# One pipeline of 64 attention units for four samples, in place of two pipelines of 32

## What was changed

The two blocks become one block of 16 steps and 64 units for the four samples. Before the units stand only the norm of sample 0, the projections of its first three steps and its values, and 24 score tiles. Within the 16 units of a sample the queues also hold the norms, transposes and values of the next sample, one query and one key projection for the step three ahead, and the output projection, norm, feed-forward and last norm of the sample before. The outer and the first inner norm become one. The stacks are no longer staged through DRAM: 24 DMAs per step copy 32 rows of one lane each from SBUF to SBUF; before, a step had four DMAs out to DRAM and six back. The row maxima share the bank ring of the exponentials, the feed-forward's hidden tiles share the three slots of the attention weights, and the Gelu's table is loaded between units and the exponential's table again behind it. After the units stands the output projection and feed-forward of sample 3.

```diff
-        if narrow:
-            self.R = Ring([one(6)], self.sem("R_full"), self.sem("R_free"))
+        if narrow or self.kind == "self":
+            self.R = Ring([one(6 if narrow else 7)], self.sem("R_full"), self.sem("R_free"))
         if self.kind:
             self.S = Ring([one(5)], self.sem("S_full"), self.sem("S_free"))
+        if narrow or self.kind == "attention":
             self.N = Ring([one(7)], self.sem("N_full"), self.sem("N_free"))
-        else:
+        if not self.kind:
             self.S = Ring([one(5), one(7)], self.sem("S_full"), self.sem("S_free"))
         self.block = self.stack.enter_context(self.nc.Block())
         return self
...
-def block_self_half(core, h):
-
-    core.half(h)
-    with ExitStack() as mem, Block(core, "s1" + "ab"[h], "attention") as b:
...
+def block_self(core):
+
+
+    STEPS, UNITS, PER = 4 * PAIR, 16 * PAIR, 16
+    core.half(None)
+    scale = DH ** -0.5
+    with ExitStack() as mem, Block(core, "s1", "self") as b:
         sb = core.sb(mem, b.name + "_")
-        t = attention_tensors(core, sb, "self")
-        xo = sb("x_out", [P, HALF * NT, D])
-        outer = Norm(b, "outer", core.x, core.n)
-        first = Norm(b, "first", core.n, core.n)
-        norm = Norm(b, "norm", core.x1, core.n)
-        turn = Turn(b, "turn", norm)
-        col = lambda k: (lambda m: core.bias[:, k + m:k + m + 1])
-        att = Attention(b, "att", "self", t, DH ** -0.5, "a1q", col(0), "a1k", col(4))
-        tail = Tail(b, "a1", att, xo, 8)
-        last = Norm(b, "last", core.x1, core.n)
+        mx = sb("score_max", [P, 2, NT, 4])
+        nm = sb("neg_max", [P, NT, 4, 2], BF16)
+        p = sb("weights", [P, 3, 4, T])
+        rs = sb("inv_sums", [P, T])
+        sm = sb("sums", [P, T])
+        qs = sb("q_stack", [P, 3, 4, T], F32R)
+        ks = sb("k_stack", [P, 3, 4, T], F32R)
+        pm = sb("masked", [P, 2, 4, P])
+        vv = sb("v_self", [P, 2, NT, T])
+        ot = sb("heads_out", [P, 4, T])
+        xo = sb("x_out", [P, 2 * NT, D])
...
+        def place(i):
+
+            return i + sum(PER * u + 8 < i for u in range(1, PAIR))
+
+        def place_hidden(u):
+            return place(PER * (u + 1) + 8) + 1 if u < PAIR - 1 else UNITS + PAIR - 1
...
+        def stage(n, kind, part):
+            if n < 3:
+                return p[:, n, 2 * kind + part, :].bitcast(F32R)
+            return (core.nl4 if part else core.nh4)[:, 2 + kind, :]
+
+        def landed(eng, n, kinds=(0, 1)):
+            for kind in kinds:
+                eng.wait_ge((s_q, s_k)[kind][n % 3], 192 * (n // 3 + 1))
...
+        def pieces(i):
+
+            n, kt = divmod(i, 4)
+            n, first = (n + 1, 8 + 4 * kt) if kt < 2 else (n + 2, 4 * kt - 8)
+            return [(n, k // 4, k % 4) for k in range(first, first + 4)] if n < STEPS else []
...
+            def project(n, kind):
+                u, m = divmod(n, 4)
+                w = ("a1q", "a1k")[kind]
+                turn_ring(u).done(pe, ("turn", u))
+                bank = proj_ring(n).fill(pe, item(n, kind))
+                cut = m * P, m * P + P
+                three(bank, (core.W(w, 0, *cut), core.W(w, 1, *cut)), (nl, nh)).then_inc(proj_ring(n).full, 1)
...
+            def side(u, k):
+                if u + 1 < PAIR:
+                    if k == 4:
+                        turn(u + 1)
+                    if k in (8, 12):
+                        project_values(u + 1, k // 4 - 2)
+                    if k in (9, 13):
+                        project_values(u + 1, k // 4)
+                if k % 4 >= 2 and (k < 4 or u + 1 < PAIR):
+                    project(4 * u + 3 + k // 4, k % 2)
+                if u:
+                    if k == 3:
+                        out(u - 1)
+                    if k == 5:
+                        turn_out(u - 1)
+                    if k == 8:
+                        widen(u - 1)
+                    if k == 9:
+                        narrow(u - 1)
...
+            for i in range(UNITS):
+                todo = pieces(i)
+                after_gelus = i > PER and i % PER == 9
+                if after_gelus:
+                    for piece in todo:
+                        scores(piece)
+                    sums(i - 1)
+                    values(i - 1)
+                    todo = []
+                for lane in range(4):
+                    exps(i, lane)
+                    if todo:
+                        scores(todo[lane])
+                    if lane == 1 and i % 4 == 2 and i // 4 + 1 < STEPS:
+                        turn_max(i // 4 + 1)
+                    if lane == 1 and i and not after_gelus:
+                        sums(i - 1)
+                    if lane == 3 and i and not after_gelus:
+                        values(i - 1)
+                side(*divmod(i, PER))
...
+            def gelus(u):
+                slot_free(a, place_hidden(u))
+                for m in range(4):
+                    bank = b.A.read(a, ("li2", u, m))
+                    a.activation(hidden(u)[:, m, :], bank, ACT.Gelu, bias=core.bias[:, 8 + m:9 + m]).then_inc(b.A.free, 1)
...
+            def powers(u, k):
+                if u + 1 < PAIR:
+                    if k == 1:
+                        outer.gpsimd(g, u + 1)
+                    if k == 3:
+                        norm.gpsimd(g, u + 1)
+                if u:
+                    if k == 4:
+                        tail.gpsimd(g, u - 1)
+                    if k == 11:
+                        last.gpsimd(g, u - 1)
...
+            def mid(u, k):
+
+                if k == 5 and u + 1 < PAIR:
+                    lo(u + 1)
+                if k == 6 and u:
+                    out_lo(u - 1)
+                if k == 10 and u:
+                    narrow(u - 1)
+                if k % 4 == 3 and (k < 4 or u + 1 < PAIR):
+                    project(4 * u + 3 + k // 4, 0)
+                if k % 4 == 0 and (k == 4 or k > 4 and u + 1 < PAIR):
+                    project(4 * u + 2 + k // 4, 1)
+                if k == 0 and u:
+                    project(4 * u + 2, 1)
...
+            def side(u, k):
+                if u and k == 4:
+                    tail.apply(v, u - 1, xt, x_out(u - 1)).then_inc(s_tn, 1)
+                if u + 1 < PAIR:
+                    if k == 0:
+                        outer.vector(v, u + 1, x(u + 1))
+                    if k == 1:
+                        inner(u + 1)
+                    if k == 2:
+                        inner_stats(u + 1)
+                    if k == 3:
+                        norm.apply(v, u + 1, xn, x1(u + 1)).then_inc(s_n, 1)
+                    if k in (8, 12):
+                        project_values(u + 1, k // 4 - 2)
+                    if k in (9, 13):
+                        project_values(u + 1, k // 4)
                 if u:
-                    turn.vector(v, (0,))
-                norm.vector_stats(v, us=(u,))
-
-            for u in range(HALF):
-                outer.vector_stats(v, us=(u,))
-            outer.vector_apply(v, (0,))
-            first.vector_stats(v, outer, (0,))
-            outer.vector_apply(v, (1,))
-            to_norm(v, 0)
-            first.vector_stats(v, outer, (1,))
-            norm.vector_apply(v, (0,))
-            to_norm(v, 1)
-            norm.vector_apply(v, (1,))
-
-            def project(v, u):
-                att.vector_project(v, u, att.late)
-                if u == 0:
-                    turn.vector(v, (1,))
-                for kt in range(NT):
-                    bank = b.D.read(v, ("v", u, kt))
-                    v.tensor_tensor(t.vv[:, u, kt, :], bank, core.vb1[:, :], ALU.add).then_inc(b.D.free, 1)
-
-            project(v, 0)
-            att.vector(v, ch, lambda v: project(v, 1), tail.vector_out, (tail.vector_begin, tail.vector_turn))
-
-            def finish(v, u):
-                last.vector_stats(v, us=(u,))
-                last.vector_apply(v, (u,))
-                v.wait_ge(last.s_n, u + 1)
-                gains(v, core, ch, "ln2", u)
-
-            tail.vector(v, finish)
+                    if k == 3:
+                        out(u - 1)
+                        out_stats(u - 1)
+                    if k == 10:
+                        last_stats(u - 1)
+                    if k == 11:
+                        last.gains(v, ch, u - 1, x1(u - 1), x1(u - 1), "ln2")
...
+            for i in range(UNITS):
+                n, kt = divmod(i, 4)
+                todo = pieces(i)
+                for piece in todo[:2]:
+                    largest(piece)
+                mid(*divmod(i, PER))
+                for piece in todo[2:]:
+                    largest(piece)
+                if kt == 1 and n + 1 < STEPS:
+                    negate(n + 1)
+                if kt == 2 and n + 1 < STEPS:
+                    max_rows(n + 1)
+                if kt == 2 and n:
+                    divide(n - 1)
+                side(*divmod(i, PER))
...
         @b.block.sync
         def _(sp):
...
```

(331 more changed lines are left out.)

153 lines of the change are left out of this document (137 added, 16 removed).

## What the kernel has to compute

```python
# _L1_xattn_ref, called with xx = _layernorm(x)
x = _ln(xx, ln1_g, ln1_b)
x = x + _mha(x, x, a1_..., causal=True)
x = _ln(x, ln2_g, ln2_b)

def _mha(x, y, ...):                      # for the self attention y is x
    xn = _ln(x, lnx_g, lnx_b); yn = _ln(y, lny_g, lny_b)
    q = jnp.einsum('bsc,hcd->bhsd', xn, wq)
    k = jnp.einsum('btc,hcd->bhtd', yn, wk)
    v = jnp.einsum('btc,hcd->bhtd', yn, wv)
    a = jax.nn.softmax(jnp.einsum('bhsd,bhtd->bhst', q, k) * D ** (-0.5), axis=-1)
    if causal:
        a = a * mask                      # after the softmax: future keys stay in its sum
    o = jnp.einsum('bhst,bhtd->bhsd', a, v)
    o = o.transpose(0, 2, 1, 3).reshape(x.shape[0], x.shape[1], H * D)
    x_out = x + o @ li1_w + li1_b
    h = jax.nn.gelu(_ln(x_out, ln3_g, ln3_b) @ li2_w + li2_b, approximate=False)
    return x_out + h @ li3_w + li3_b
```

## Baseline

| | before |
|---|---|
| time, median of 3 runs | 1636.94 us (1636.13 to 1638.51) |
| the profiled execution's own time | 1635.26 us |
| its span in the trace | 1633.6 us |
| TensorE matmul busy | 1233.9 us (76%) |
| VectorE busy | 1001.1 us (61%) |
| ScalarE busy | 624.1 us (38%) |
| GpSimd busy | 438.9 us (27%) |

### Profiler output for the unedited kernel

One profiled execution on the slowest core, in us unless ns is written; L12 is line 12 of the kernel. 1 busy time (PEld: TensorE's weight loads), 2 busy tenths in 40 slices (PEclk: granted clock), 3 DMA queues, 4 the chain that ended last, 5 costly groups with the idle time before them and its releaser, 6 DMA issues. The chain is left out here.

```text
span 1633.6 us, 19501 instructions
## 1 busy us (share of the span) xinstructions
PE 1233.9 (76%) x6812; PEld 789.2 (48%) x6812; DVE 1001.1 (61%) x2407; ACT 624.1 (38%) x1048; POOL 438.9 (27%) x334
## 2 busy tenths in 40 slices
PE   4677797894789983789985695587588977775884
PEld 3333675773444443444434553363466656553333
DVE  3763798798677746667744654554454543667634
ACT  1354343343256553246552253244222221332550
POOL 1220554553024452024451233214210000003112
PEclk8688798797689997689997577777778885885895
DMA  5210201000843300843300730270000000002000
GB/s 167 50 40 1 78 1 52 26 1 1 232 128 82 75 1 1 227 134 78 78 2 8 218 72 1 61 217 20 27 17 15 1 1 1 12 12 51 22 18 26
DMA packets 56656, 92.05 MB, mean 56 GB/s; under 512 B 14255, under 2 KB 19711, under 8 KB 56047
## 3 DMA queue, kind: packets, MB, share of 16 engines
q1 hardware_dynamic: 56559, 90.80, 20.5%
HBM read 56.03 MB, written 27.49 MB: 51 GB/s over the span
## 5 line engine op out<-in xcount | busy, mean ns | idle before, releaser
L285 POOL TENSOR_TENSOR rstd<-var_eps,consts 128x4 f32<-128x4 f32 (+1 forms) x50 | 50.0, 1009 | 465.3 <-DVE var_eps L267 465.3
L310 PE MATMUL banks<-consts,x_norm 128*128 128x128 f32 x144 | 36.4, 409 | 150.9 <-DVE x_norm L292 147.4
L310 PEld LDWEIGHTS banks<-consts,x_norm 128*128 128x128 f32 x144 | 23.9, 204 | 166.2 <-DVE x_norm L292 158.7
L925 DVE TENSOR_REDUCE s1b_score_max<-banks 128x1 f32<-128x512 f32 x128 | 82.7, 686 | 29.8 <-PE banks L910 29.5
L925 DVE TENSOR_REDUCE s1a_score_max<-banks 128x1 f32<-128x512 f32 x128 | 82.6, 686 | 28.6 <-PE banks L910 28.4
L987 ACT ACTIVATE s1b_weights<-banks 128x512 f32<-128x512 f32 x128 | 70.1, 593 | 50.9 <-PE banks L977 50.4
L987 ACT ACTIVATE s1a_weights<-banks 128x512 f32<-128x512 f32 x128 | 70.0, 593 | 49.7 <-PE banks L977 49.2
L1003 POOL TENSOR_TENSOR s1b_masked<-s1b_weights,consts 128x512 f32<-128x512 f32 x32 | 41.0, 1280 | 120.1 <-ACT s1b_weights L987 120.1
L1003 POOL TENSOR_TENSOR s1a_masked<-s1a_weights,consts 128x512 f32<-128x512 f32 x32 | 40.9, 1279 | 118.6 <-ACT s1a_weights L987 118.6
L316 ACT ACTIVATE normT_hi<-banks 128x512 fp32r<-128x512 f32 x36 | 21.0, 593 | 122.9 <-PE banks L310 122.9
L910 PE MATMUL banks<-s1b_k_stack,s1b_q_stack 96*128 96x512 f32 x128 | 58.3, 471 | 5.2 <-DVE s1b_score_max L925 4.1
(11 more groups left out here) (591 smaller groups left out, 3587.1 us busy)
## 6 DMA issues: line engine op xcount, KB each, us to landing
qk_scratch<-s1a_weights SPq DMA_DIRECT2D x32, 256.0 KB, 3.2
qk_scratch<-s1b_weights SPq DMA_DIRECT2D x32, 256.0 KB, 3.3
s1a_q_stack<-qk_scratch SPq DMA_DIRECT2D x24, 256.0 KB, 4.6
s1a_k_stack<-qk_scratch SPq DMA_DIRECT2D x24, 256.0 KB, 6.7
s1b_q_stack<-qk_scratch SPq DMA_DIRECT2D x24, 256.0 KB, 4.6
s1b_k_stack<-qk_scratch SPq DMA_DIRECT2D x24, 256.0 KB, 6.7
w1a_q_stack<-qk_scratch SPq DMA_DIRECT2D x24, 256.0 KB, 4.6
w1b_q_stack<-qk_scratch SPq DMA_DIRECT2D x24, 256.0 KB, 4.3
```

Source lines behind the costliest of these rows:

```text
L285: g.tensor_tensor(c.rstd[0:p, a], c.ve[0:p, a], c.K("half", 0, self.each, p), ALU.pow).then_inc(self.s_rstd, 1)
L310: mm = pe.transpose(bank[:, t * P:(t + 1) * P], self.core.n[:, NT * u + t, :], self.core.K("ident"))
L925: ins = v.tensor_reduce(self.t.mx[:, n % 2, t, lane:lane + 1], bank, AX, ALU.max)
```

## On the chip

The edit cost 2.8% of the run time.

The changed kernel takes 1683.35 us (1680.50 to 1683.89, 4 runs) against 1636.54 us of the kernel before on the same chip: a ratio of 1.0285, 95% interval 1.0263 to 1.0307. It is slower by 47 us where 34 us less were forecast. Its profiled span is 1682.0 us.

The account below looks back on a forecast made before the run. TensorE's program order was taken to bound the units, with the stack copies a second bound. 55 + 330 + 36 + 34 = 455 us against 491.7 gave 1600 us, with VectorE-TensorE waits 1603 us, range 1568 to 1636.

Parts of the forecast that it names:

- Outside the units: Before and behind the units: one head of 55 us and one tail of 34 us stay, removing about 134 us.
- TensorE's added work, 62 us: Between the units: added projections, value tiles, feed-forward products and scores take TensorE from 268 to 330 us, 5.2 us a unit.
- The wait for the copies: At new stacks: 16.2 us from release to first score; 12 steps stall up to 5 us, taken as 3, 36 us.
- all other waits at 3 us, and the full clock: Within the units: VectorE and TensorE waits raise 1600 to 1603 us; TensorE's rate comes from a stretch at full clock.
- strongest case to the other side: Copies stall every step 5 us, table loads and VectorE's waits cost 45 us, TensorE's clock falls: 1655 us; slower 0.14.

## Afterwards

### Why the kernel became slower, and where the prediction went wrong

**The main cause is the issue time of the 24 SBUF to SBUF copies of a step.** The new kernel copies each step's query and key rows into one of three stack slots. A slot's release, 24 issues of about 0.63 us from one to the next, the landing of the last one, and the two units that use the new stack until they release the next slot form a loop of 30.0 us for a step of four units, and in the 360 us in the middle of the block TensorE stood 53 us before the first score on a new stack. With 16 copies a step instead of 24, and nothing else changed, the kernel took 1631.6 us, level with the kernel before (ratio 0.9983, 0.9959 to 1.0006): 49 us less than the changed kernel, about the whole loss of 47 us. (The copies left out are those of some stack rows from the fourth step on; those rows keep what an earlier step left, so such a kernel shows a time and nothing else.) With 8 copies it took 1633.8 us, no less: the copies then lie beside the two units and cost no time. The Trainium skill says in "DMA: Bandwidth & Descriptors", under "Issuing engines are not separate DMA queues", that the time to initiate a DMA is usually small relative to the DMA itself; for one copy the traces have 0.59 us to issue and 2.0 us to land, so a third and not quite small. But 24 issues follow each other on one queue: they take 15.1 us or more, and the last landing adds only about 2 us.

**Outside the units: right.** One head of 55 us and one tail of 34 us were forecast, and they are 55 and 34 us. The merge takes 135 us away there.

**TensorE's added work, 62 us: right, by an estimate.** Busy time times granted clock estimates the work at the full clock. The units after have 360.6 us at 0.88, which is 317 us; those of before have 129.3 us at 0.98 and 129.4 us at 0.97, 252 us together. That is 65 us more. With 8 copies a step it comes to 319 us (342.8 us at 0.93), and with ScalarE writing the row maxima as well to 317 us (337.1 us at 0.94), so the size of the work holds while the units shrink from 452 to 397 and 377 us.

**The wait for the copies: right mechanism, too small.** The prediction had the issues, the landing and the two units beside them, and 16.2 us from release to first score; it was 17.7 us. It allowed a wait of up to 5 us a step and then took 3 us, 36 us in all; the waits were 5.3 us each, and leaving out copies gave back 49 us. The full 5 us that it had worked out were the right ones to take: every step runs through the loop, and none of the rows spoke for less. Beside the wait itself it costs the clock: after a stand of 4.8 us products that had started 0.23 us apart start 0.43 us apart for about 5 us, and the stretch has a granted clock of 0.86, between the levels of 1.2 and 2.4 GHz, where 110 us in the middle of a block had 1.00 before the change.

**The step that failed: all other waits at 3 us, and the full clock.** The prediction had TensorE's program order bound the units: 330 us at the clock of before, 36 us for the copies, and 3 us for waits between VectorE and TensorE, although it had VectorE's load close to TensorE's. Leaving out copies brought the kernel only level with the one before. Without its 36 us for copies the forecast is 1567 us; with 8 copies a step the kernel took 1633.8 us. There TensorE waited 42 us of the 397 us of its units behind VectorE, where the units of both old blocks had 7 us. The prediction's own strongest case to the other side had all three pieces, the full stall of 5 us, VectorE's waits and a falling clock; at 1655 us it was 28 us short.

Part of this is that VectorE's durations were taken over from the old order. VectorE copies each step's row maxima from one head of the step to the other three; these copies, 1.10 us for three in the kernel before, took 1.77 to 4.14 us in 14 steps after, because the new order lets GpSimd's mask and residual additions run at the same moment. TensorE's next score waits for a bank that VectorE frees only behind them, in the half of the loop that no copy hides. With ScalarE writing these rows and all else as changed the kernel took 1658.8 us, 23 us less; with 8 copies as well it took 1612.3 us (ratio 0.9830), so both costs are real and add up. That the lengthening, and not the copies as such, costs the 23 us is argued from the traces and not tested. The Trainium skill states in "SBUF — State Buffer", under "Who interferes with whom", that VectorE in its two-port modes and GpSimd hold the ports they share one instruction at a time and the other blocks fully; the trace is in line with it, in that three copies that meet three GpSimd instructions take 4.13 us and end 0.3 us behind the last of them, but no trace shows the mode.

**Going back through DRAM in the merged pipeline** took 1659.0 us, 24 us less than the changed kernel and still slower than before (ratio 1.0137): ten DMAs issue in under 5 us, but the keys leave 4.0 to 12.2 us behind the queries and start their round trip late.

By what the edits gave back, of the 80 us between forecast and time about 13 are the copies (49 for 36), about 23 the row copies, and some 44 the rest. The trace after cuts the 83 us by which its units exceed the forecast (452 us for 330 + 36 + 3) another way. TensorE stands 91 us, of which 57 are the copies and 23 waits behind VectorE; the forecast has room for 48 (36 + 3, and the 9 us of the old units), so 43 us are missing there. The clock below full costs some 43 us by the estimate above (360.6 less 317), for 6 in the old units, so 37 us are missing there, and the work itself is 3 us more. The waits are measured, the cost of the clock is estimated; no run sets the clock apart from the waits, so how much of its cost each wait brings stays open.

### What to carry to other kernels

In a ring of buffers find the loop from a buffer's release to its next release, and add up what lies in it: issues on one queue one by one, the landing, and the work up to the next release; work that runs beside the copies does not shorten it. Many small copies on one queue cost by their number, so count issues before bytes. When work of several engines is laid side by side, the durations of the old order hold only where the same engines are idle beside them: check VectorE's instructions on SBUF against what GpSimd will do at that moment. And once waits are forecast inside a stretch, do not carry over the full clock that it had without them: here it fell from about 0.98 to 0.88, which cost about as much as the waits that had been left out.

### What the runs showed of the hardware

- A copy of 64 KB from SBUF to SBUF holds the issue queue for 0.59 us in the median; a DMA of 256 KB to or from DRAM holds it for 0.34 to 0.43 us in the median. The 24 copies of a step move 1.5 MB in 15.1 us, in a stretch with a DMA busy share of 0.22.
- VectorE's three copies of 8x512 elements: 1.10 us with GpSimd idle, 1.8 to 2.0 us with one GpSimd instruction beside them, 4.10 to 4.14 us with three.
- VectorE's subtraction that forms the second part of the negated maxima (128x16 elements): 0.18 us in the kernel before, about 1.19 us beside a GpSimd addition.
